# AdaLN block with a gated scan attention and a mixture of experts: attention written out step by step with another order on every engine, and the experts' second product with joined weights

## The chip, the core and the metric

The kernel runs on one core of one Trainium2 chip. The metric is device microseconds of one execution, the median of three runs. Lower is better.

## What is computed

`x` is 4 sequences of 1024 tokens with 256 channels, all float32. Cut to what matters:

```python
mod = silu(c) @ wmod                         # six rows of 256 for each sequence: sa, ca, ga, sb, cb, gb
ga, gb = (kept away from zero by 0.25)
h = layernorm(x) * (1 + ca) + sa
q, v, gate = h @ Wq.T, h @ Wv.T, silu(h @ Wg.T)
state = scan over the tokens: lam * state + v
y = layernorm(q * state) * ln_gamma + ln_beta
x = x + ga * ((y * gate) @ Wo.T)
h = layernorm(x) * (1 + cb) + sb
logits = h @ Wr + br                         # 8 experts, the best 2 of each token, capacity 1229 rows
for each expert e: ye = gelu(rows @ W1[e] + b1[e]) @ W2[e] + b2[e]      # 256 -> 1024 -> 256
x = x + gb * (sum of the two experts' rows, each times its gate)
```

## The kernel before

**Numbers.** Every float32 product is made of three fp32r matmuls: the operands are split in a high part (a cast to fp32r) and a low part (the rest), and high x high, high x low and low x high are added in PSUM (`product`, lines 342 to 344).

**Attention, some 215 us.** The 32 tiles of 128 tokens are taken in 16 groups of two. One group needs, in order: the statistics of x, 1/std, the normalised x, its transpose, the affine h and its high and low part; the values (12 matmuls), the queries (12), the gate (12); the scan (`state`, line 1185) and its product with the queries (`ysb`, line 1198); the transpose of that, its statistics (`st_y`), 1/std (`rs_xy`, `nr_xy` on POOL, lines 389 to 395), the normalised `yn` (line 718), its transpose (line 842), the affine `z` (line 669), times the gate (`zg`, line 1192), high and low part, the output product (12 matmuls, `wohi` and `wolo`), the residual `x1` (line 1237), its statistics, the rows `h2` (three operations a tile on POOL, lines 402, 409, 415), their transpose, and the logits (line 881, added to the bias in `LG`, line 1202).

This is a software pipeline: `step(s)` on every engine holds parts of several groups, and `sweep` calls steps -2 to 3 and 14 to 18 written out and steps 4 to 13 from a hardware loop of two steps. The engines meet only through semaphores, so what counts is the order in each engine's own queue. On TensorE a step is: values of group s, transpose of yn(s-1), queries(s), logits(s-3), transpose of y(s), transpose of x(s+1), gate(s), output product(s-1), transpose of h2(s-2). On VectorE: scan(s), `zg`(s-1), `ysb`(s), logits(s-3), statistics of x(s+2), low part of z(s-1), statistics of y(s), low part of h(s+1), residual(s-1) and its statistics. ScalarE begins a step with z(s-1) and has yn(s) near its end. POOL has 1/std and the six operations of h2(s-2), then 1/std of x(s+2) and y(s).

**Ramp-out and routing, to 229 us.** After the last step VectorE makes h2 of group 15 and the low parts of the first expert's weights (`W1lo`, `W2lo`, lines 1150 and 1155, from casts of ScalarE in the same stretch), picks the two experts of each token (`select`, 26 tiles early and 6 at the end), and computes the gather tables; POOL gathers the first rows.

**Experts, 229 us to the end.** Each of 8 experts has up to 10 tiles of 128 rows, in three chunks of 512, 384 and up to 334 columns. `up` makes 8 blocks of hidden units a chunk (6 matmuls each, PSUM banks 0 to 3 in turn), ScalarE applies gelu (line 772) into one of four `g32` tiles, VectorE casts it to `ghi` (line 1407) and makes `glo` (line 1409). `down` makes the tiles of the chunk before: 24 matmuls of 256 columns each, PSUM banks 4 and 5 in turn. VectorE adds b2 (`yu`, line 1377; this frees the bank), applies the gates (`yb`), and POOL scatter-adds the tile to the output. The third chunk is the spare one: by the expert's load it is computed in full, for two tiles only, or left out. The next expert's weights are split in between on ScalarE and VectorE (lines 780, 787, 1392, 1398).

SP's queue holds the loads and stores: at about 45 us it issues together the zeroing of spare rows, both weights of expert 0 and b2 (1.0 to 1.3 MB each), and then for each group the stores of the gb row, x1 and h2.

## Time and profile before

| | |
|---|---|
| median of 3 runs | 642.5 us (642.27 to 642.72) |
| the profiled execution's own time | 642.07 us |
| its span in the profile | 640.2 us |
| TensorE busy | 576.2 us (90%), 4134 matmuls |
| VectorE busy | 458.0 us (72%) |
| ScalarE busy | 270.8 us (42%) |
| POOL busy | 362.6 us (57%) |
| mean granted TensorE clock | 0.962 |

The profiled execution's own time is 1.9 us above its span; all sums are made against it. PE is TensorE's matmul part and PEld its weight load, DVE is VectorE, ACT ScalarE, POOL GpSimd, SP the queue that issues most DMAs. In a timeline row the columns are start, duration, engine, line, operation, out<-in, count, and in brackets the idle time before it with what ended it. A matmul's duration is its latency; matmuls overlap, so what one costs in a stream is the distance of two starts.

### The profile page before, as it was taken

The numbers are of one execution on the slowest core, as the hardware profiler recorded it, in microseconds if no ns is written. First come the engines' busy times: TensorE is split into PE (matmuls) and PEld (weight loads), VectorE is DVE, ScalarE is ACT, GpSimd is POOL, SyncE is SP. The second block draws the span as 40 slices with busy tenths as digits, with TensorE's granted clock in tenths as the row PEclk, the third lists the DMA queues.
The fourth block names the chain that finished last, engine by engine and source line by source line (L and its number), as shares of the span: only waits on it lengthen the run. The fifth ranks groups of instructions, "written<-read, shape, count | busy, mean of one in ns | idle before, by whom it ended". The sixth has DMA issues, their size and how long they took to land.

```text
span 640.2 us, 12473 instructions
## 1 busy us (share of the span) xinstructions
PE 576.2 (90%) x4134; PEld 544.3 (85%) x4134; DVE 458.0 (72%) x1076; ACT 270.8 (42%) x484; POOL 362.6 (57%) x407
## 2 busy tenths in 40 slices
PE   4877898888966589999999999999999999999994
PEld 2677787888855489989999999999999999998994
DVE  2775777787778968778676769776769776776653
ACT  4354656665552265335234236234236233443210
POOL 6368877787881472654554575644575644452233
PEclk9998999999995799999999999999999999999997
DMA  7379222212123363553473484573484563352223
GB/s 261 117 206 363 78 74 74 98 49 98 67 83 107 93 182 100 119 154 64 86 193 82 76 223 92 105 187 83 77 222 91 106 185 82 67 84 26 26 25 35
DMA packets 54298, 72.67 MB, mean 114 GB/s; under 512 B 9048, under 2 KB 45788, under 8 KB 53984
## 3 DMA queue, kind: packets, MB, share of 16 engines
q0 software_dynamic: 17488, 31.16, 25.2%
q1 hardware_dynamic: 35920, 39.16, 18.8%
q10 hardware_dynamic: 832, 1.58, 0.7%
q8 instruction: 36, 0.59, 0.4%
q14 instruction: 22, 0.18, 0.1%
HBM read 47.84 MB, written 24.04 MB: 112 GB/s over the span
## 4 chain that ended last, share of the span: by engine, by line
PE 57%; DVE 5%; issue 2%; DMA 1%; ACT 0%; DVEq 0%; ACTq 0%; POOL 0%; POOLq 0%
PE psum L342 18%; PE psum L344 18%; PE psum L343 18%; PE psum L968 3%; DVE glo L1409 2%; DVE ghi L1407 1%; DVE W1lo L1392 1%; DMA xg<-token_rows,gidx 1%; DVE yu L1377 0%; ACT hThi L763 0%; DVE hTlo L1359 0%; DVE hTlo L1348 0%; PE psum L977 0%; DVE gs L1371 0%; DVE yb L1381 0%
## 5 line engine op out<-in xcount | busy, mean ns | idle before, releaser
L619 POOL DMA_INDIRECT out<-yb,sidx x77 | 122.1, 1586 | 173.9 <-DVE yb L1381 143.7
L772 ACT ACTIVATE g<-psum,b1c 128x512 f32<-128x512 f32 (+2 forms) x168 | 101.7, 612 | 126.3 <-PE psum L344 121.4
L342 PE MATMUL psum<-W2hi,ghi 128*128 128x256 f32 (+1 forms) x536 | 151.8, 283 | 0.8 <-DVE yu L1377 0.8
L344 PE MATMUL psum<-W2hi,glo 128*128 128x256 f32 (+1 forms) x536 | 151.5, 283 | 0.0
L343 PE MATMUL psum<-W2lo,ghi 128*128 128x256 f32 (+1 forms) x536 | 151.2, 282 | 0.0
L342 PE MATMUL psum<-hThi,W1hi 128*128 128x384 f32 (+3 forms) x344 | 120.2, 349 | 1.6 <-DVE hTlo L1348 1.4
L343 PE MATMUL psum<-hTlo,W1hi 128*128 128x384 f32 (+3 forms) x344 | 117.7, 342 | 0.0
L344 PE MATMUL psum<-hThi,W1lo 128*128 128x384 f32 (+3 forms) x344 | 117.7, 342 | 0.0
L604 POOL DMA_INDIRECT xg<-token_rows,gidx x80 | 90.9, 1137 | 32.4 <-issue 31.8
L1409 DVE TENSOR_TENSOR glo<-g,ghi 128x512 fp32r<-128x512 f32 (+2 forms) x168 | 100.7, 600 | 5.8
L342 PEld LDWEIGHTS psum<-W2hi,ghi 128*128 128x128 f32 (+1 forms) x536 | 101.1, 189 | 1.6 <-DVE yu L1377 1.4
L343 PEld LDWEIGHTS psum<-W2lo,ghi 128*128 128x128 f32 (+1 forms) x536 | 101.2, 189 | 0.2
L344 PEld LDWEIGHTS psum<-W2hi,glo 128*128 128x128 f32 (+1 forms) x536 | 101.0, 188 | 0.0
L1407 DVE CAST ghi<-g 128x512 fp32r<-128x512 f32 (+2 forms) x168 | 65.4, 390 | 26.9 <-ACT g L772 25.5
L1377 DVE TENSOR_TENSOR yu<-psum,b2r 128x256 f32<-128x256 f32 x80 | 33.7, 422 | 70.1 <-PE psum L344 63.6
L342 PEld LDWEIGHTS psum<-hThi,W1hi 128*128 128x128 f32 x344 | 64.9, 189 | 6.3 <-issue 1.8
L344 PEld LDWEIGHTS psum<-hThi,W1lo 128*128 128x128 f32 x344 | 64.8, 188 | 4.8
L343 PEld LDWEIGHTS psum<-hTlo,W1hi 128*128 128x128 f32 x344 | 64.9, 189 | 4.2
L342 PE MATMUL psum<-hhi,whi 128*128 128x256 f32 x192 | 60.0, 313 | 2.2 <-issue 2.2
L343 PE MATMUL psum<-hlo,whi 128*128 128x256 f32 x192 | 55.8, 291 | 0.0
L344 PE MATMUL psum<-hhi,wlo 128*128 128x256 f32 x192 | 55.7, 290 | 0.0
L763 ACT ACTIVATE hThi<-psum 128x384 fp32r<-128x384 f32 (+2 forms) x46 | 20.9, 508 | 81.6 <-PE psum L968 58.2
(184 smaller groups left out, 998.1 us busy)
## 6 DMA issues: line engine op xcount, KB each, us to landing
W1raw<-w SPq DMA_DIRECT2D x8, 1024.0 KB, 5.5
W2raw<-w SPq DMA_DIRECT2D x8, 1024.0 KB, 5.8
X<-x SPq DMA_DIRECT2D x16, 256.0 KB, 2.9
token_rows<-GB SPq DMA_DIRECT2D x16, 256.0 KB, 2.7
out<-x SPq DMA_DIRECT2D x16, 256.0 KB, 2.2
token_rows<-h SPq DMA_DIRECT2D x16, 256.0 KB, 2.5
out<-zeros SPq DMA_DIRECT2D x1, 1280.0 KB, 7.2
xg<-token_rows,gidx POOLq DMA_INDIRECT x80, 3.8
```

What stands on the lines that cost most here:

```text
L342: eng.matmul(dst, lh, rh, start=(i == 0), stop=False)
L343: eng.matmul(dst, lh, rl, start=False, stop=False)
L344: mm = eng.matmul(dst, ll, rh, start=False, stop=(i == n - 1))
L604: pool.indirect_dma_start(out=xg[o][:, t, :], out_offset=None, in_=rows_dram, in_offset=bass.IndirectOffsetOnAxis(ap=gidx[:, e, t:t + 1].b ...
L619: pool.indirect_dma_start(out=out, out_offset=bass.IndirectOffsetOnAxis(ap=sidx[:, e, t:t + 1].bitcast(U32), axis=0), in_=yb[:, t, :], in_ ...
L763: act.activation(hThi[:, k, at(o, c)], psum[:, 6 + k, 0:n], ACT.Copy).then_inc(s_thi, 1)
L772: act.activation(g32[m % NG][:, 0:n], psum[:, m % 4, 0:n], ACT.Gelu_apprx_tanh, bias=b1c[:, e, m:m + 1]).then_inc(s_gelu, 1)
L968: tr = pe.transpose(psum[:, 6 + k, i * P:(i + 1) * P], xg[o][:, t0 + i, k * P:(k + 1) * P], ident[:])
L1377: v.tensor_tensor(u[0:M, :], psum[0:M, 4 + (TILES_BEFORE[c] + i) % 2, 0:D], b2r[0:M, e, :], ALU.add).then_inc(s_yu, 1)
L1392: v.tensor_tensor(W1lo[:, k, :], W1raw[:, k, :], f32(W1hi[:, k, :]), ALU.subtract)\
L1407: v.tensor_copy(ghi[:, m, at(o, c)], g32[m % NG][:, 0:n]).then_inc(s_ghi, 1)
L1409: v.tensor_tensor(glo[:, m, at(o, c)], g32[m % NG][:, 0:n], f32(ghi[:, m, at(o, c)]), ALU.subtract)\
```

## The change

**Attention.** `sweep` and the hardware loop are gone, and all 16 steps are written out in another order. TensorE: values(s), queries(s), transposes of yn(s-1) and x(s+1), logits(s-4), transpose of y(s), gate(s), transpose of h2(s-3), output product(s-1). VectorE: scan(s), `ysb`(s), `zg`(s-1), logits(s-4), statistics of y(s), low part of z(s-1), means, low part of h(s+1), a piece of the first expert's weights (steps 8 to 14), residual(s-1), statistics of x(s+3) and x1(s-1). POOL makes h2(s-3) first and then one 1/std for x(s+2), y(s) and h(s-2) together. SP's big loads are spread over the steps. **Ramp-out.** The last two groups' h2 is made on VectorE by four fused operations a group, the last four groups' logits lie in PSUM banks of their own, 24 tiles are selected early and 8 late, and 19 matmuls whose results nobody reads (`spin_attention`) stand between the last products on TensorE. **Experts.** W2's high and low part lie side by side; `ghi` meets both in one matmul of 512 columns, `glo` meets the high part in one of 256. VectorE adds the two halves in two steps (`yub`, `yu`). The cast to `ghi` is now on ScalarE, one block behind gelu.

```diff
-        W2hi, W2lo = ([sb(f"{n}0", [P, KF, D], F32R)] for n in ("W2hi", "W2lo"))
+        W2hl = [sb("W2hl0", [P, KF, 2, D], F32R)]
...
-            for s in range(-2, 4):
-                step(s, s % 2)
-            with eng.Fori(2, GROUPS // 2 - 1) as i:
-                step(2 * i, 0)
-                step(2 * i + 1, 1)
...
+            for s in range(-2, GROUPS):
+                if has(s - 3):
+                    h2_normed(s - 3)
+                    h2_scaled(s - 3)
+                    h2_shifted(s - 3)
...
+                rstds(s)
...
+                if 12 <= s:
+                    first_w2_lo(s - 12)
...
+            for g in range(GROUPS):
+                store_rows(g)
+                if has(g + 2):
+                    store_x1(g + 2)
...
+                if g == 0:
+                    sp.dma_start(W1raw[:], w1[0].rearrange("(k p) f -> p k f", p=P)).then_inc(s_w1, 16)
+                if g == 2:
+                    sp.dma_start(W2raw[:], w2[0].rearrange("(k p) d -> p k d", p=P)).then_inc(s_w2, 16)
+                if g == 8:
+                    sp.dma_start(b2r[:], b2.partition_broadcast(P)).then_inc(s_b2, 16)
...
+            for s in range(GROUPS):
...
+                values(s)
...
+                queries(s)
+                if has(s - 1):
+                    turn_yn(s - 1)
+                if has(s + 1):
+                    turn_xn(s + 1)
+                if has(s - 4):
+                    logits(s - 4)
+                turn_y(s)
...
+                gates_of(s)
+                if has(s - 3):
+                    turn_h2(s - 3)
...
+                if has(s - 1) and s < GROUPS - 1:
+                    outputs_of(s - 1)
...
+            def gelu_hi(e, o, c, m):
...
+                act.wait_ge(s_gelu, KF * q + m + 1)
+                need(act, s_w2ps, ET * e + TILES_BEFORE[c - 1] if c >= 1 else ET * (e - 1) + TILES_BEFORE[NCH - 1])
+                act.activation(ghi[:, m, at(o, c)], g32[m % NG][:, 0:n], ACT.Copy).then_inc(s_ghi, 1)
...
+                    if m > ms.start:
+                        gelu_hi(e, o, c, m - 1)
+                gelu_hi(e, o, c, ms.stop - 1)
...
-                        product(pe, dst, [(ghi[:, m, cols], glo[:, m, cols], w2h[:, m, :], w2l[:, m, :])
-                                          for m in range(KF)], s_w2ps)
+                        for m in range(KF):
+                            pe.matmul(dst, ghi[:, m, cols], w2[:, m].rearrange("p h d -> p (h d)"),
+                                      start=(m == 0), stop=False)
+                            mm = pe.matmul(dst[:, 0:D], glo[:, m, cols], w2[:, m, 0, :],
+                                           start=False, stop=(m == KF - 1))
+                        mm.then_inc(s_w2ps, 1)
                     else:
-                        pe.matmul(dst[:, 0:8], ghi[:, 0, cols], w2h[:, 0, 0:8], start=True, stop=True)\
+                        pe.matmul(dst, ghi[:, 0, cols], w2[:, 0].rearrange("p h d -> p (h d)"), start=True, stop=True)\
                             .then_inc(s_w2ps, stands_for)
...
+                    v.tensor_tensor(ub[0:M, :], y[:, D:2 * D], b2r[0:M, e, :], ALU.add).then_inc(s_yub, 1)
+                    v.wait_ge(s_yub, T + 1)
+                    v.tensor_tensor(u[0:M, :], y[:, 0:D], ub[0:M, :], ALU.add).then_inc(s_yu, 1)
...
-                    v.wait_ge(s_gelu, KF * q + m + 1)
-                    v.tensor_copy(ghi[:, m, at(o, c)], g32[m % NG][:, 0:n]).then_inc(s_ghi, 1)
                     v.wait_ge(s_ghi, KF * q + m + 1)
```

VectorE in a step of attention, before: one pass of the loop's second half (`zg` is z times gate of the group before, `ysb` the queries times the state, `LG` the logits, `st`/`mv` statistics and means, `x_1` the residual).

```order
L1185 SCALAR_TENSOR_TENSOR state<-lamt,state,psum 128x256 x2
L1192 TENSOR_TENSOR zg<-z,gate 128x512
L1198 TENSOR_TENSOR ysb<-psum,state 128x512
L1202 TENSOR_TENSOR LG<-psum,rb 128x16
L1213 TENSOR_TENSOR zglo<-zg,zghi 128x512
L367 BN_STATS st_y<-psum 128x6 x2
L376 BN_AGGR mv_xy<-st_y 128x2 x2
L1229 TENSOR_TENSOR hlo<-h_1,hhi 128x512
L1237 TENSOR_TENSOR x_1<-X,psum 128x512
```

The same engine and place in the changed kernel, step 8:

```order
L1314 SCALAR_TENSOR_TENSOR state<-lamt,state,psum 128x256 x2
L1323 TENSOR_TENSOR ysb<-psum,state 128x512
L1331 TENSOR_TENSOR zg<-z,gate 128x512
L1358 TENSOR_TENSOR LG<-psum,rb 128x16
L1278 BN_STATS st_y<-psum 128x6 x2
L1338 TENSOR_TENSOR zglo<-zg,zghi 128x512
L1287 BN_AGGR mv<-st_y 128x2 x2
L1345 TENSOR_TENSOR hlo<-h_1,hhi 128x512
L1390 TENSOR_TENSOR W1lo<-W1raw,W1hi 128x512
L1353 TENSOR_TENSOR x_1<-X,psum 128x512
```

`ysb` now stands ahead of `zg`, the statistics of y ahead of the low part of z, and a piece of the first weights ahead of the residual.

ScalarE in the spare chunk of an expert, changed kernel (`g_0` to `g_3` are the four gelu tiles; `hThi` are the next expert's rows). Before, the `ghi` rows stood on VectorE, ahead of each `glo`, and `W1hi` followed the eighth gelu at once.

```order
L821 ACTIVATE hThi<-psum 128x512 x2
...
L838 ACTIVATE g_0<-psum,b1c 128x334
L838 ACTIVATE g_1<-psum,b1c 128x334
L829 ACTIVATE ghi<-g_0 128x334
L838 ACTIVATE g_2<-psum,b1c 128x334
L829 ACTIVATE ghi<-g_1 128x334
L838 ACTIVATE g_3<-psum,b1c 128x334
...
L849 ACTIVATE W1hi<-W1raw 128x1024 x2
```

The casts of `ghi` now stand between the gelus, and the cast of the next W1 comes behind all of them.

## Rows read from the trace of the kernel before

**Rows 1.** Page, part 2: TensorE's busy tenths in 40 slices

```profile
PE   4877898888966589999999999999999999999994
```

**Rows 2.** Busy time by stretch: stretch, its length, PE, PEld, DVE, ACT, POOL, PEclk, DMA share, GB/s

```profile
100.00:120.00 20.00, 17.35 (x145) 16.81 (x144) 15.32 (x41) 12.19 (x25) 15.70 (x27) 1.00 0.23 79
180.00:200.00 20.00, 11.35 (x70) 10.34 (x69) 15.10 (x36) 8.50 (x13) 13.01 (x21) 0.73 0.24 80
370.00:412.00 42.00, 42.00 (x290) 39.98 (x288) 33.42 (x73) 16.51 (x29) 27.74 (x21) 1.00 0.63 145
```

**Rows 3.** Timeline of one step of attention, 98 to 110 us

```profile
100.37 0.66 PE L842 MATMUL psum<-ident,ysb 128*128 128x128 f32 x4 [0.31 <-DVE ysb L1198]
...
102.35 0.76 DVE L367 BATCH_NORM_STATS2 st_y<-psum 128x6 f32<-128x256 f32 x2
...
104.12 0.46 PEld L842 LDWEIGHTS psum<-ident,h 128*128 128x128 f32 x4
...
105.88 0.20 POOL L395 TENSOR_TENSOR nr_xy<-nm_xy,rs_xy 128x4 f32<-128x4 f32 x1
106.11 1.02 ACT L718 ACTIVATE yn<-psum,nr_xy,rs_xy 128x256 f32<-128x256 f32 x2 [2.18 <-POOL nr_xy L395]
...
107.27 0.65 PE L842 MATMUL psum<-ident,yn 128*128 128x128 f32 x4 [1.02 <-ACT yn L718]
...
109.18 0.69 DVE L1192 TENSOR_TENSOR zg<-z,gate 128x512 f32<-128x512 f32 x1 [0.27 <-ACT z L669]
109.19 0.96 PE L881 MATMUL psum<-rw,h2T 128*128 128x8 f32 x8
109.79 0.68 DVE L1198 TENSOR_TENSOR ysb<-psum,state 128x512 f32<-128x512 f32 x1
```

**Rows 4.** The scans (min/median/max ns, first and last start), and VectorE from 50 to 84 us

```profile
L1185 DVE TENSOR_TENSOR_SCAN state<-lamt,state,psum x32: 717/725/748, 19.6 to 177.3; 128x256 f32<-128x256 f32 x32
```

```profile
63.09 0.69 DVE L1237 TENSOR_TENSOR x<-X,psum 128x512 f32<-128x512 f32 x1 [3.42 <-DMA out<-x]
...
76.21 1.39 DVE L1185 TENSOR_TENSOR_SCAN state<-lamt,state,psum 128x256 f32<-128x256 f32 x2 [0.85 <-PE psum L344]
```

**Rows 5.** Group of instructions: busy us, mean ns, idle before; POOL's last operation of h2

```profile
L415 POOL TENSOR_TENSOR h<-xn,MB 128x256 f32<-128x256 f32 x30 | 24.5, 836 | 3.2 <-POOL xn L409 3.0
```

**Rows 6.** Timeline of VectorE in the ramp-out

```profile
179.61 0.69 DVE L1198 TENSOR_TENSOR ysb<-psum,state 128x512 f32<-128x512 f32 x1
...
198.46 0.74 DVE L402 TENSOR_SCALAR xn<-x,nm_h,rs_h 128x256 f32<-128x256 f32 x2 [1.35 <-POOL rs_h L392]
...
202.10 2.35 DVE L1155 TENSOR_TENSOR W2lo<-W2raw,W2hi 128x1024 fp32r<-128x1024 f32 x2
...
207.52 0.21 DVE L1144 TENSOR_TENSOR OH<-rt_sc,rm_i 128x48 bf16<-128x48 f32 x1
```

**Rows 7.** TensorE in an expert's second layer, and ScalarE in a chunk of 512

```profile
519.13 0.28 PE L342 MATMUL psum<-W2hi,ghi 128*128 128x256 f32 x1
...
523.09 0.28 PE L342 MATMUL psum<-W2hi,ghi 128*128 128x256 f32 x1
```

```profile
525.49 0.69 ACT L772 ACTIVATE g<-psum,b1c 128x512 f32<-128x512 f32 x1 [7.58 <-PE psum L344]
...
529.58 0.69 ACT L772 ACTIVATE g<-psum,b1c 128x512 f32<-128x512 f32 x1 [0.67 <-PE psum L344]
```

**Rows 8.** Groups of instructions by shape: busy us, mean ns, idle before

```profile
L342 PE MATMUL psum<-W2hi,ghi 128*128 128x256 f32 x520 | 147.3, 283 | 0.8 <-DVE yu L1377 0.8
L1377 DVE TENSOR_TENSOR yu<-psum,b2r 128x256 f32<-128x256 f32 x72 | 30.4, 423 | 66.2 <-PE psum L344 59.7 <-PE psum L1056 6.4
L772 ACT ACTIVATE g<-psum,b1c 128x334 f32<-128x334 f32 x40 | 21.6, 542 | 8.4 <-PE psum L344 7.4 <-DVE glo L1409 0.7
L763 ACT ACTIVATE hThi<-psum 128x512 fp32r<-128x512 f32 x14 | 7.6, 596 | 81.6 <-PE psum L968 58.2 <-PE psum L1035 23.4
L763 ACT ACTIVATE hThi<-psum 128x334 fp32r<-128x334 f32 x16 | 6.3, 449 | 0.0
```

**Rows 9.** ScalarE in a spare chunk of two tiles

```profile
271.25 2.00 ACT L780 ACTIVATE W1hi<-W1raw 128x1024 fp32r<-128x1024 f32 x2
```

More of the change, by code:

```diff
@@ L397, in h2_rows @@
[L397 to L416 removed]
+        def has(g):
+            return 0 <= g < GROUPS
@@ L590, in _ @@
+            for part in range(2):
+                gate_pairs(part)
             pool.wait_ge(s_gidx, 1)
@@ new lines, in logits, with outputs_of @@
+            def logits(g):
+                pe.wait_ge(s_h2Ts, g + 1)
+                for t in range(TG):
+                    for k in range(KD):
+                        mm = pe.matmul(logits_at(g)[:, t * E:(t + 1) * E], h2T[g % 2][:, k, t * P:(t + 1) * P],
+                                       rw[:, k, :], start=(k == 0), stop=(k == KD - 1))
+                mm.then_inc(s_lg, 1)
+            def outputs_of(g):
+                q, b = g % 2, g // GPB
+                pe.wait_ge(s_zghi, g + 1)
+                pe.wait_ge(s_zglo, g + 1)
+                if g == 0:
+                    pe.wait_ge(s_modrow, 2)
+                need(pe, s_x1, g)
+                pe.wait_ge(s_wo, 3 * (b + 1))
+                for t in range(TG):
+                    ts = slice(t * P, (t + 1) * P)
+                    product(pe, bank(BO)[:, t, :], [(zghi[q][:, k, ts], zglo[q][:, k, ts], wohi[:, b, k, :],
+                                                     wolo[:, b, k, :]) for k in range(KD)],
+                            s_o if t == TG - 1 else None)
@@ L924, in spin @@
+            turn_h2(GROUPS - 1)
+            spin_attention(2)
+            logits(GROUPS - 1)
             def spin(n):
@@ new lines, in means, with x_stats @@
+            def means(n, g):
+                v.wait_ge(s_st[n], TG * g + TG)
+                if g >= 2:
+                    v.wait_ge(s_rs, rstd_done(g - 2 + {"x": -XS, "y": 0, "h": HS}[n]))
+                hold(v)
+                for t in range(TG):
+                    v.bn_aggr(mv[g % 2][:, KIND[n], t, :], st[n][g % 2][:, t, :]).then_inc(s_mv[n], 1)
+            def x_stats(g):
+                v.wait_ge(s_x[g % 2], 16 * (g // 2 + 1))
+                stats("x", g, lambda t: X[:, TG * g + t, :])
@@ new lines, in _ @@
+            for g in range(2):
+                x_stats(g)
+                means("x", g)
+            mod_columns()
+            attn_w_lo()
+            h_lo(0)
+            attention_gate_row()
+            for s in range(GROUPS - 1):
+                states(s)
+                y_product(s)
+                if s == 0:
+                    x_stats(2)
+                    means("x", 2)
+                if has(s - 1):
+                    gated(s - 1)
+                if has(s - 4):
+                    logits_in(s - 4)
+                y_stats(s)
+                if has(s - 1):
+                    z_lo(s - 1)
+                means("y", s)
+                if has(s + 1):
+                    h_lo(s + 1)
+                if s == 1:
+                    other_mod_rows()
+                if 8 <= s < 12:
+                    first_w1_lo((s - 8) // 2, s % 2)
+                if 12 <= s:
+                    first_w2_lo(s - 12)
+                if has(s - 1):
+                    residual(s - 1)
+                if has(s + 3):
+                    x_stats(s + 3)
+                if has(s - 1):
+                    h_stats(s - 1)
+                if has(s + 3):
+                    means("x", s + 3)
+                if has(s - 1):
+                    means("h", s - 1)
@@ new lines, in _ @@
+            states(GROUPS - 1)
+            y_product(GROUPS - 1)
+            logits_in(GROUPS - 5)
+            y_stats(GROUPS - 1)
+            means("y", GROUPS - 1)
+            gated(GROUPS - 2)
+            z_lo(GROUPS - 2)
+            select(GATE_PARTS[0], 0)
+            first_w2_lo(3)
+            gated(GROUPS - 1)
+            residual(GROUPS - 2)
+            z_lo(GROUPS - 1)
+            h_stats(GROUPS - 2)
+            means("h", GROUPS - 2)
+            last_centred(GROUPS - 2)
@@ L1252, in _ @@
+            residual(GROUPS - 1)
+            h_stats(GROUPS - 1)
+            means("h", GROUPS - 1)
+            last_shifted(GROUPS - 2)
+            last_centred(GROUPS - 1)
+            last_shifted(GROUPS - 1)
+            logits_in(GROUPS - 4)
+            logits_in(GROUPS - 3)
+            select(GATE_PARTS[0], 1)
+            logit_delta(GATE_PARTS[0])
+            logits_in(GROUPS - 2)
+            logits_in(GROUPS - 1)
             for k in range(TOPK):
-                select(slice(TA, TILES), k)
```

772 lines of the change are left out of this document (387 added, 385 removed).

## The prediction

> **What bounds the kernel now.** I read the busy slices first, then the busy time of stretches, then the timeline of one step of attention, of the ramp-out and of one expert. The slices [rows 1] show two programs. From about 229 us on TensorE is at 9 in every slice but the last: the experts. Before that it is at 6 to 9 with holes: attention, ramp-out and routing. In a stretch of the experts TensorE is busy for 42.00 of 42 us, and VectorE for 33.4 and ScalarE for 16.5 [rows 2]: there only less work on TensorE helps, and work may move to ScalarE. In steady attention nobody is full: TensorE 17.4, VectorE 15.3, POOL 15.7, ScalarE 12.2 of 20 us [rows 2]. Something that goes round between them sets the step.
>
> It can be read in one step [rows 3]. Follow TensorE: the transpose of y at 100.37; then VectorE's statistics of y from 102.35 and POOL's 1/std, ready at 106.08; yn on ScalarE until 107.13; its transpose at 107.27, after TensorE had waited 1.02 us; z; `zg` at 109.18; and behind `zg` in VectorE's queue `ysb`, until 110.47, on which the next transpose of y hangs. That is a round trip of some 10.1 us, and it holds every step: the 16 groups' scans run from 19.6 us to 176.6 us (the 32nd begins at 177.3, one scan of 0.72 after the 31st) [rows 4]. The sixth group's begins at 76.2, so the last ten steps take 10.05 us each and the first five 11.3; in these VectorE waited 3.42 us for a store of x1 that was queued behind the big loads [rows 4].
>
> TensorE's own work in a step is less: 48 matmuls of 256 columns at 0.12 us (33 starts lie between 519.13 and 523.09 us [rows 7]), which is 5.8; four transposes of 0.46 us, 1.8; the logits, 0.96 [rows 3]. Sum 8.6 us.
>
> **The change, part by part.** All of it is set against the profiled execution, 642.07 us, which lies 0.4 us below the median of the three runs. One execution of the changed kernel should scatter as little, so I take the sum as the median.
>
> *Start.* The first x is normalised before the weights are cast, each product waits only for its own weights' low part, and one row less of the modulation stands on VectorE ahead of the first scan at 19.6 us [rows 4]. The loads at the start remain. No row prices this; I bound it by nothing and by four operations of some 0.7 us, 3 us, and take **-2**, nearer to the upper end, since the reordered operations stand directly before the first scan.
>
> *The steps.* In the new order `ysb`(s) is ahead of `zg`(s-1), and queries(s) ahead of the transpose of yn(s-1). The round trip through z is cut. What is left is a loop of two engines. From the end of one transpose of y: gate product 1.44 (12 x 0.12), transpose of h2 0.46, output product 1.44, some 0.2 until it is seen, residual 0.69, two pairs of statistics at 0.76 and their means, 2.0 together, scans 1.4, `ysb` 0.68, transpose 0.66 [rows 3, 4]. Sum 9.0 us. TensorE's own 8.6 us lie beside it. The loop through POOL is a little looser: statistics of y to 1/std 3.7 (102.35 to 106.08), 0.7 for the low part of z and 0.3 for a third kind in between, yn 1.0, then the transposes of yn and x, the logits and the transpose of y, 2.5: 8.2. POOL loses one of its two 1/std and has h2 ahead of the joined one, six operations of some 0.84 us [rows 5], 5.0; it begins when the last 1/std ends and should be over when the next means arrive. The pieces of the first weights (0.7 us in each of seven steps on VectorE) fit in the wait for the output product, where VectorE would otherwise stand; if that wait were gone they would cost 7 x 0.7 = 5 us. ScalarE's casts of them, 1.0 us each in four steps, have more room (12.2 of 20 us). SP's loads of 1 MB now lie two to six steps apart, so the 3.42 us wait should not come back. The loop's branches go too. I take 9.2 us a step, 0.2 above the loop for semaphores, and apply it to the early steps as well, since they lack h2 and logits but have the modulation rows. 15 x 9.2 = 138 against 157.0: **-19.0**. Ends: 8.7 (TensorE alone) gives -26.5, the old 10.05 gives -6.
>
> *To the last `ysb`.* It ended 3.7 us after the last scan began (176.6 to 180.3 [rows 4, 6]); now it needs 1.4 + 0.68. **-1.5**.
>
> *Ramp-out.* From the last `ysb` to the last chosen expert VectorE takes 27.4 us (180.3 to 207.7 [rows 6]). Moved out of it are 4.7 us of low parts of weights, of which only 0.7 remains, and part of which stood in the wait for the last logits and was covered (W1's two pieces cost as much as W2's, 2.35). h2 of the last two groups takes two fused operations a tile, half of them while POOL makes 1/std, where VectorE waited 1.35 us. The output product and logits of the last group run at 0.73 of the clock [rows 2]; the spins should hold it up. Against this, the second selection of 24 tiles now stands between the last h2 and the last logits, and by my count outlasts their way over TensorE and ScalarE by 1 us. Laid out by hand the stretch takes 23 us: **-4.5**, between 0 (the spins, 19 of 0.23 to 0.43 us, are on the path) and -7. After that the counts, tables and first gather are the same chain on VectorE. The 1/(1+e) of the gates is cut in two, so the first part can begin early.
>
> *Experts, TensorE.* A matmul of 256 columns costs 0.120 us, one of 512 costs 0.227 (gelu starts at 525.49 and 529.58 are three blocks of six matmuls apart, 4.09 / 18 [rows 7]). Three of 256 cost 0.360, the pair 0.347. That is 0.0128 us for each of 536 triples (520 whole ones [rows 8] and 16 of 78 rows): **-6.9**. The seven matmuls that stand for tiles left out grow from 8 columns to 512: +1.2. Below, nothing saved; above, twice as much if the weight load were the limit, which no row shows.
>
> The Trainium skill, "TensorE: Matmul & The Clock Gate", section "Back-to-back issue gap", gives N/2.4 + 2.5 ns for a warm stream. By it a triple would save only 2.5 ns, 1.3 us in all, and the time would be some 5.5 us above mine. The rows speak against it: 0.120 us is 13 ns above 256/2.4.
>
> *Experts, VectorE and ScalarE.* VectorE loses 168 casts and gains 80 additions of 0.42 us [rows 8]. Per output tile it has then `yub`, `yu`, `yb` and a piece of W2, 2.0 us, against 2.8 of TensorE. On ScalarE a block of 512 columns costs 0.69 + 0.60 less an overlap of 0.1 to 0.2, against 1.36 on TensorE [rows 7, 8]; the new wait for `s_w2ps` in front of each cast is for a product that stands ahead of the current one in TensorE's queue, so the gelu behind it is not held. The spare chunk with two tiles is tight: TensorE needs 0.72 us a block, ScalarE 0.54 + 0.45 less 0.2 = 0.79, and the cast of the next W1 (2.0 us) now comes behind all eight, where it ran beside VectorE's work before [rows 9]. Counted from the first gelu at 266.5, the eight blocks end near 273.0, W1hi at 275.0, W1lo's second half (1.2) near 276.3, the gates and the two additions near 277.5, 0.9 us later than the `yu` of now, which was just in time (0.8 us of waits in all [rows 8]). Three experts: +2.7. The last tiles have one addition more: +0.4. Together **-2.6** for the experts.
>
> Sum: -2 - 19.0 - 1.5 - 4.5 - 2.6 = -29.6, so 612.5; I write 612.
>
> **The rivals.**
> *A. The loop through POOL still sets the step.* For it: POOL is the second busiest, and three means must arrive before one 1/std. Against: its loop has 0.8 us less by the sum. The step would be 9.9: +10.5, 622.5.
> *B. TensorE is the only limit*, and all waits vanish in the ramp-out too: 15 x 0.5 + 2.5 less, 602.
> *C. The experts gain nothing.* Either the pair costs nearly what the triple did (+5.5 to +6.9, 618 to 619; this is where the first page's rule leads), or ScalarE's queue is too full with gelu, cast, rows and both weights. If the four banks don't cover its lag, each spare and each 384 block costs the difference 0.1 to 0.3 us: +6 to +8, 620. For it: the waits of gelu on VectorE's `glo` exist already [rows 8]. The Trainium skill, "ScalarE: Activation LUTs", section "Rules for kernel authors", sends plain elementwise work to VectorE; by that rule the cast is better where it was. The row agrees that it costs 0.60 us on ScalarE, but ScalarE has the room.
> *D. Slower than before.* POOL's h2 of a step, 5.0 us [rows 5], comes into the loop. It is ahead of 1/std in POOL's queue; if it begins only when the step's means are there (because its buffers, or the transpose of the h2 before, come late), the loop is 8.2 + 5.0, some 13 us. 15 x 3.8 = 57 more: 669. It decides from 11.2 us a step on (612 + 30). Against: h2(s-3) waits for nothing of step s.
> That the change does nothing for the step would need another round trip of 10 us; I found none.
>
> **How the numbers follow.** Mine 0.64, A 0.12, B 0.12, C 0.08, D 0.04. The range 602 to 623 reaches from B to A and takes in C and the ends of the start, the ramp-out and the product; D and about a tenth in the tails are left out. A measurement of this kernel tells 0.2%, 1.3 us, from no change. Faster 0.95, the same 0.01, slower 0.04.
>
> **What would show it.** Scans about 9.2 us apart, `ysb` right behind its scan, TensorE waiting briefly for `ysb` and no longer for yn. First scan near 17.5, last `ysb` near 157, first rows gathered near 201. In an expert matmuls of 512 and 256 columns with starts 0.227 and 0.120 apart, and short waits of TensorE for `yu` behind the spare chunk. I am wrong if steps stay near 10, if W1lo's pieces stand before a waiting TensorE, or if TensorE waits for gelu.

## The result, and the profile after

The changed kernel takes 615.12 us (614.71 to 617.35) where the kernel before took 642.38 in the same comparison: ratio 0.957, 95% interval 0.9555 to 0.959. The profiled execution took 614.71 us with a span of 612.9. Cut at the same four events in both traces (start of the first scan, end of the last `ysb`, end of the last chosen expert `OH`, start of the first `hTlo`), it reads:

| stretch | before | after | difference | forecast |
|---|---|---|---|---|
| to the first scan | 19.62 | 19.26 | -0.4 | -2 |
| first scan to the end of the last `ysb` | 160.68 | 137.80 | -22.9 | -20.5 |
| to the last `OH` | 27.43 | 24.03 | -3.4 | -4.5 |
| to the first `hTlo` (routing) | 22.18 | 21.44 | -0.7 | 0 |
| to the end (experts) | 410.29 | 410.37 | +0.1 | -2.6 |

So nearly the whole gain is attention and ramp-out; the experts, over half of the time, were edited and moved by nothing. A last row like this scatters: in four more profiles whose experts have the same code (experiments 7 to 10) it reads 409.7 to 409.9, so half a microsecond there tells nothing.

The page, TensorE's busy tenths, against [rows 1]. Of attention's 7s and 8s most are 9s now; the 5 is the routing:

```profile
PE   4878999999895899999999999999999999999993
```

Busy time by stretch, columns as in [rows 2]:

```profile
100.00:120.00 20.00, 19.48 (x168) 18.99 (x167) 18.38 (x50) 14.58 (x28) 16.06 (x25) 1.00 0.26 87
163.00:175.00 12.00, 10.27 (x63) 8.79 (x62) 10.53 (x25) 2.85 (x5) 5.75 (x8) 0.86 0.42 143
370.00:412.00 42.00, 41.27 (x243) 36.53 (x242) 29.84 (x61) 23.70 (x50) 28.59 (x20) 1.00 0.65 139
```

In steady attention TensorE went from 17.35 to 19.48 of 20 us: it is nearly full. In the experts the opposite happened: 42.00 of 42 became 41.27. Work left TensorE, and waits came in.

One step of attention, timeline of all engines (start, duration, engine, line, operation, out<-in, count, wait), to be held against [rows 3]:

```profile
101.72 0.20 POOL L540 TENSOR_TENSOR nr<-nm,rs 128x4 f32<-128x4 f32 x1
101.96 1.02 ACT L685 ACTIVATE yn<-psum,nr,rs 128x256 f32<-128x256 f32 x2 [1.19 <-POOL nr L540]
...
102.94 1.36 DVE L1314 TENSOR_TENSOR_SCAN state<-lamt,state,psum 128x256 f32<-128x256 f32 x2
103.22 0.60 PE L908 MATMUL psum<-ident,yn 128*128 128x128 f32 x4
...
104.01 0.66 PE L908 MATMUL psum<-ident,xn 128*128 128x128 f32 x4 [0.20 <-ACT xn L676]
104.39 0.69 DVE L1323 TENSOR_TENSOR ysb<-psum,state 128x512 f32<-128x512 f32 x1
...
104.81 1.88 POOL L567 TENSOR_TENSOR h<-xn,MB 128x256 f32<-128x256 f32 x2 [0.17 <-POOL xn L557]
...
105.00 1.09 DVE L1331 TENSOR_TENSOR zg<-z,gate 128x512 f32<-128x512 f32 x1
105.32 0.63 PE L908 MATMUL psum<-ident,ysb 128*128 128x128 f32 x4
...
106.09 0.74 DVE L1278 BATCH_NORM_STATS2 st_y<-psum 128x6 f32<-128x256 f32 x2
...
107.91 0.41 POOL L531 TENSOR_SCALAR ve<-mv 128x6 f32<-128x6 f32 x1 [1.22 <-issue]
...
110.43 0.20 POOL L540 TENSOR_TENSOR nr<-nm,rs 128x4 f32<-128x4 f32 x1
...
111.58 1.36 DVE L1314 TENSOR_TENSOR_SCAN state<-lamt,state,psum 128x256 f32<-128x256 f32 x2
```

`ysb` follows its scan, `zg` comes behind it, and the transpose of yn no longer waits for yn (it waited 1.02 us). A short wait is left in each steady step, 0.20 to 0.32 us, for xn, which ScalarE makes right behind yn and so behind POOL's 1/std (`nr`). From 102.94 to 111.58 is 8.64 us. The first steps are not like this: the scans of the first four groups start at 19.26, 26.59, 39.54 and 48.36; between the second and third, 12.95 us, VectorE makes the rest of the modulation rows.

An expert's boundary, timeline of VectorE, ScalarE and TensorE (for each matmul row one of a pair):

```profile
243.13 0.40 PE L1170 MATMUL psum<-W2hl,ghi 128*128 128x512 f32 x1
...
245.06 2.04 ACT L849 ACTIVATE W1hi<-W1raw 128x1024 fp32r<-128x1024 f32 x2
...
246.19 2.36 DVE L1610 TENSOR_TENSOR W1lo<-W1raw,W1hi 128x1024 fp32r<-128x1024 f32 x2 [0.40 <-ACT W1hi L849]
...
248.73 0.42 DVE L1594 TENSOR_TENSOR yub<-psum,b2r 128x256 f32<-128x256 f32 x1
249.18 0.42 DVE L1596 TENSOR_TENSOR yu<-psum,yub 128x256 f32<-128x256 f32 x1
249.64 0.48 DVE L1599 SCALAR_TENSOR_TENSOR yb<-yu,gs,xg 128x256 f32<-128x256 f32 x1
249.66 0.50 PE L1170 MATMUL psum<-W2hl,ghi 128*128 128x512 f32 x1 [0.72 <-DVE yu L1596]
```

The first tile of the middle chunk is ready in PSUM near 246.1 us, but VectorE makes `W1lo` first. The third tile needs the first one's bank, so TensorE waits for `yu`. Two parts of the page show it, the shares of the engines in the chain that ended last and the group of the second layer, to be held against [rows 8]:

```profile
PE 55%; DVE 9%; ACT 5%; issue 4%; DMA 1%; POOL 0%; ACTq 0%; DVEq 0%; POOLq 0%
...
L1170 PE MATMUL psum<-W2hl,ghi 128*128 128x512 f32 (+1 forms) x536 | 189.7, 395 | 3.1 <-DVE yu L1596 3.1
```

To separate work from waits I added up the distances from each start to the next in the second layer, and took out what exceeds the usual distance by 0.1 us or more. Before: 195.8 us, of which 2.4 are such gaps. After: 195.4, of which 6.1. So the matmuls themselves became 4.2 us shorter (stand-ins included), and waits ate 3.7 of it. VectorE and ScalarE have 14% of the chain; with the move of experiment 4 they have 7%, and TensorE 66. The waits stand at all seven boundaries and end at 249.7, 302.2, 349.6, 397.7, 445.1, 494.2 and 551.4 us; one more, at 268.2, stands in the one spare chunk that is left out.

### The profile page after: what moved, and what is told of

The parts are those of the page before. It is cut to its first block, busy times and chain, and to the rows that moved or that the text cites. A ratio compares the mean times of both kernels' runs of the same rounds, so it can differ in the third digit from the quotient of the medians.

```text
span 612.9 us, 10961 instructions
## 1 busy us (share of the span) xinstructions
PE 566.5 (92%) x3620; PEld 508.2 (83%) x3621; DVE 431.4 (70%) x992; ACT 337.6 (55%) x656; POOL 345.0 (56%) x360
## 4 chain that ended last, share of the span: by engine, by line
PE 55%; DVE 9%; ACT 5%; issue 4%; DMA 1%; POOL 0%; ACTq 0%; DVEq 0%; POOLq 0%
PE psum L1170 16%; PE psum L339 9%; PE psum L341 9%; PE psum L340 9%; PE psum L1172 8%; PE psum L1084 3%; DVE W1lo L1610 2%; ACT ghi L829 2%; ACT g L838 2%; DVE yu L1596 1%; DMA xg<-token_rows,gidx 1%; DVE yub L1594 1%; DVE ohlo L1509 1%; ACT W1hi L849 1%; PE psum L964 1%
## 5 line engine op out<-in xcount | busy, mean ns | idle before, releaser
L633 POOL DMA_INDIRECT out<-yb,sidx x77 | 126.3, 1640 | 170.5 <-DVE yb L1599 127.2
L1170 PE MATMUL psum<-W2hl,ghi 128*128 128x512 f32 (+1 forms) x536 | 189.7, 395 | 3.1 <-DVE yu L1596 3.1
L1625 DVE TENSOR_TENSOR glo<-g,ghi 128x512 fp32r<-128x512 f32 (+2 forms) x168 | 96.7, 596 | 87.1 <-ACT ghi L829 86.9
L1172 PE MATMUL psum<-W2hl,glo 128*128 128x256 f32 (+1 forms) x536 | 150.0, 280 | 0.0
L1170 PEld LDWEIGHTS psum<-W2hl,ghi 128*128 128x128 f32 (+1 forms) x536 | 99.8, 186 | 28.5 <-DVE yu L1596 5.4
L1172 PEld LDWEIGHTS psum<-W2hl,glo 128*128 128x128 f32 (+1 forms) x536 | 100.2, 187 | 0.2
L829 ACT ACTIVATE ghi<-g 128x512 fp32r<-128x512 f32 (+2 forms) x168 | 89.3, 556 | 0.0
L1594 DVE TENSOR_TENSOR yub<-psum,b2r 128x256 f32<-128x256 f32 x80 | 33.6, 420 | 41.7 <-PE psum L1172 41.6
L1599 DVE SCALAR_TENSOR_TENSOR yb<-yu,gs,xg 128x256 f32<-128x256 f32 x80 | 39.4, 492 | 2.8
L339 PEld LDWEIGHTS psum<-hhi,whi 128*128 128x128 f32 x192 | 37.1, 193 | 2.9 <-issue 2.9
```

What stands on the lines that cost most here:

```text
L339: eng.matmul(dst, lh, rh, start=(i == 0), stop=False)
L633: pool.indirect_dma_start(out=out, out_offset=bass.IndirectOffsetOnAxis(ap=sidx[:, e, t:t + 1].bitcast(U32), axis=0), in_=yb[:, t, :], in_ ...
L829: act.activation(ghi[:, m, at(o, c)], g32[m % NG][:, 0:n], ACT.Copy).then_inc(s_ghi, 1)
L1170: pe.matmul(dst, ghi[:, m, cols], w2[:, m].rearrange("p h d -> p (h d)"), start=(m == 0), stop=False)
L1172: mm = pe.matmul(dst[:, 0:D], glo[:, m, cols], w2[:, m, 0, :], start=False, stop=(m == KF - 1))
L1594: v.tensor_tensor(ub[0:M, :], y[:, D:2 * D], b2r[0:M, e, :], ALU.add).then_inc(s_yub, 1)
```

## The experiments

Twelve kernels were run. Each is a change of one part; ratios are to the kernel before, measured on the same chip, and the stretches are those of the table above.

**1 to 3. Which half of the experts' edit costs what.** First the attention alone: the expert layer as before, on the changed attention.

```diff
-                        for m in range(KF):
-                            pe.matmul(dst, ghi[:, m, cols], w2[:, m].rearrange("p h d -> p (h d)"),
...
+                        product(pe, dst, [(ghi[:, m, cols], glo[:, m, cols], w2[:, m, 0, :], w2[:, m, 1, :])
+                                          for m in range(KF)], s_w2ps)
...
-                    v.tensor_tensor(ub[0:M, :], y[:, D:2 * D], b2r[0:M, e, :], ALU.add).then_inc(s_yub, 1)
-                    v.wait_ge(s_yub, T + 1)
-                    v.tensor_tensor(u[0:M, :], y[:, 0:D], ub[0:M, :], ALU.add).then_inc(s_yu, 1)
+                    v.tensor_tensor(u[0:M, :], y[:, 0:D], b2r[0:M, e, :], ALU.add).then_inc(s_yu, 1)
...
-                    if m > ms.start:
-                        gelu_hi(e, o, c, m - 1)
-                gelu_hi(e, o, c, ms.stop - 1)
...
+                    v.tensor_copy(ghi[:, m, at(o, c)], g32[m % NG][:, 0:n]).then_inc(s_ghi, 1)
```

> The changed attention and ramp-out with the expert layer of before (three matmuls of 256 columns, the casts of gelu's output on VectorE, one addition per output tile). Theory 1, from the two traces: the expert layer as a whole gained nothing (410.3 us before, 410.4 after from the first low part of rows to the end), so this kernel takes as long as the changed one: 615.0, within 0.7. Theory 2, the term of my prediction (the experts' edits are worth 2.6 us and the loss lies elsewhere, in the clock or in what the attention leaves behind): 617.7.

614.72 us, ratio 0.9564 (0.9547 to 0.9581); the experts took 410.3 us. Theory 1 holds: without any of the experts' edits the kernel is as fast. Then each half alone (the casts back on VectorE; the three matmuls back):

> The changed kernel with the casts back on VectorE; the joined weights and the second addition stay. Theory 1 (the matmuls gain 5.2 us by their starts, 192.7 less 4.8 of waits against 194.6 less 1.5, and the waits of TensorE for yu, 4.8 us, come from the cast of W1 standing behind the casts on ScalarE): W1's cast is early again and most of the waits go, 611 to 613, TensorE idle before L1170 under 1.5 us. Theory 2 (the second addition on VectorE makes yu late, and ScalarE's casts only relieved it): VectorE gets 168 casts of 0.27 to 0.4 us more and the waits grow, 617 to 620.

> The changed kernel with three matmuls of 256 columns and one addition, the casts on ScalarE. Both theories lose the pair's 5.2 us and win back the 1.2 us of the wide stand-in matmuls: 619.1 if nothing else moves. Theory 1 (the cast of W1 is late because of ScalarE's casts): the waits for yu stay, less the 0.4 us of one addition each and less what the slower matmuls cover, 617 to 619, above the changed kernel. Theory 2 (the second addition is the cause): the waits go altogether, 615 to 616.

Joined weights with casts on VectorE: 616.22 us, ratio 0.9593 (0.9569 to 0.9617), experts 411.9 us, gaps 7.8 us. Three matmuls with casts on ScalarE: 615.09 us, ratio 0.956 (0.9537 to 0.9584), experts 410.0 us, gaps 2.2 us. This is against theory 1: with ScalarE's casts but without the second addition the gaps are those of the kernel before, and with the casts away they grow. The joined matmul makes TensorE reach the third tile sooner and the second addition makes `yu` later; the place of W1's cast is not it. Theory 2's reason stands, though its 617 to 620 for the kernel with joined weights was too high (616.22); its 615 to 616 for the three matmuls was met.

**4. The move on VectorE.** The output of one tile is taken ahead of `W1lo`.

```diff
-                        if not last:
-                            w1_lo(e + 1)
-                        outputs(e, o, 1)
+                        outputs(e, o, 1, None if last else w1_lo_after_first)
+            def w1_lo_after_first(e, piece):
+                if piece == 0:
+                    w1_lo(e)
```

> One move on VectorE: the output of the first tile of the middle chunk is taken before W1's low part is made, not after it. Theory 1 (TensorE waits because yu of that tile stands behind W1lo in VectorE's queue): six to seven waits of some 0.6 to 0.8 us go, 615.1 - 4 = 611.1, and TensorE's idle time before L1170 drops from 3.1 us to under 0.5. Rival: the wait moves one tile on, since W1lo (2.4 us) then holds back the next tile's yu, and TensorE waits there or for W1lo itself: 614.5 to 616.

609.57 us, ratio 0.948 (0.9457 to 0.9503); the experts took 404.8 us, 5.5 less, and the gaps fell to 1.3 us, all in the one spare chunk that is left out. VectorE's timeline at the same boundary, and the page's group:

```profile
246.19 0.42 DVE L1594 TENSOR_TENSOR yub<-psum,b2r 128x256 f32<-128x256 f32 x1
246.65 0.42 DVE L1596 TENSOR_TENSOR yu<-psum,yub 128x256 f32<-128x256 f32 x1
247.11 0.49 DVE L1599 SCALAR_TENSOR_TENSOR yb<-yu,gs,xg 128x256 f32<-128x256 f32 x1
247.51 2.35 DVE L1610 TENSOR_TENSOR W1lo<-W1raw,W1hi 128x1024 fp32r<-128x1024 f32 x2
249.78 0.42 DVE L1594 TENSOR_TENSOR yub<-psum,b2r 128x256 f32<-128x256 f32 x1
```

```profile
L1170 PE MATMUL psum<-W2hl,ghi 128*128 128x512 f32 (+1 forms) x536 | 188.5, 394 | 0.0
```

`yu` is ready at 247.07 in place of 249.60, and 3.1 us of idle time became 0.0. The next tile's output, at 249.78, is in time.

**5 and 6. The same move without the edits.** Is the move the gain, or does it set the edits' gain free?

> The changed attention, the expert layer of before, and the first tile's output ahead of W1's low part. Theory A (the joined weights are worth their 4.2 us of starts, 193.5 to 189.3, and the move alone only takes away what waits there are, 2.3 us): 614.7 - 2 = 612.7, some 3 us above the joined kernel with the same move (609.6). Theory B (the whole gain is the move; joined weights and casts are worth nothing even with it): 609.6.

> Joined weights and the move, but the casts of gelu's output on VectorE. Theory A (VectorE is then too full: besides the waits behind W1lo it was late for two more tiles, 1.27 us each at 377 and 474 us, which the move doesn't touch): 609.6 + 2 = 611.6, with at least two waits for yu over 1 us left. Theory B (the casts on ScalarE bring nothing): 609.6.

Old experts with the move: 614.19 us against 643.58, ratio 0.9554 (0.9536 to 0.9573), experts 408.8 us. Joined, casts on VectorE, with the move: 612.27, ratio 0.9505 (0.9487 to 0.9523), experts 407.7 us, gaps 3.6 us with the two of 1.25 us at 378.9 and 474.3 still there. Both are nearer to theory A, the first 1.5 us above its number. The experts' stretch in one table:

| experts, us | `W1lo` first | one tile's output first |
|---|---|---|
| before's form | 410.3 | 408.8 |
| three matmuls, casts on ScalarE | 410.0 | not run |
| joined, casts on VectorE | 411.9 | 407.7 |
| joined, casts on ScalarE (the change) | 410.4 | 404.8 |

With the move, joining is worth 1.1 us and ScalarE's casts 2.9 more; without it neither shows. The move alone is worth 1.5, and all of it together 5.5. Each cell is one profile and scatters by half a microsecond, so the 1.1 is the least certain of these.

**7. What made the step short.** `zg` ahead of `ysb` again, nothing else:

```diff
                 states(s)
+                if has(s - 1):
+                    gated(s - 1)
                 y_product(s)
...
-                if has(s - 1):
-                    gated(s - 1)
```

> In the attention's steps zg of the group before stands ahead of ysb again on VectorE; the order on TensorE and all else is the changed kernel's. Theory A (the cut of the round trip through z is what made the step short): ysb waits for z again, 1.3 to 1.9 us per step since z ends some 0.5 us after the scan and zg takes 0.7 to 1.1 us; TensorE covers little of it (it is busy for 19.5 of 20 us), the step grows from 8.7 to about 10, 15 x 1.3 = 20 us, 635. Theory B (POOL's joined 1/std and the reordered matmuls did it, and the place of zg matters little): 615 to 618.

635.23 us, ratio 0.9872 (0.9856 to 0.9888); first scan to last `ysb` 155.9 us, 18.1 more than the changed kernel. Theory A, near its number. In this kernel's VectorE timeline the wait is back:

```profile
104.05 1.36 DVE L1314 TENSOR_TENSOR_SCAN state<-lamt,state,psum 128x256 f32<-128x256 f32 x2
...
106.02 0.80 DVE L1331 TENSOR_TENSOR zg<-z,gate 128x512 f32<-128x512 f32 x1 [0.62 <-ACT z L696]
106.75 0.68 DVE L1323 TENSOR_TENSOR ysb<-psum,state 128x512 f32<-128x512 f32 x1
...
113.79 1.35 DVE L1314 TENSOR_TENSOR_SCAN state<-lamt,state,psum 128x256 f32<-128x256 f32 x2
```

9.74 us from scan to scan here, 10.2 on the mean of all 15. Taken back in the changed kernel, one swap on one queue costs 18 of the 22.9 us. The joined 1/std, TensorE's new order and the spread loads share the other 5, which no run splits. The swap alone on the kernel before was not run; it needn't bring 18 there, since TensorE's order is another.

**8. What bounds the step now.** Two idle matmuls of 512 columns ahead of each transpose of xn:

```diff
                 need(pe, s_h32, KD * g)
+                if g > 0:
+                    spin_attention(2, BX)
                 turn(bank(BX), xn[g % 2], g % 2).then_inc(s_xT, 1)
```

> Two matmuls of 512 columns that nobody reads, 0.46 us, stand in each of 15 steps on TensorE ahead of the transpose of xn. Theory A (TensorE's own work sets the steps now, 8.6 of 8.7 us): 15 x 0.46 = 6.9 us longer, 622.0. Theory B (the prediction's loop of 9.0 us through the residual, the scan and ysb sets them, and TensorE's 8.6 us lie beside it with 0.4 to spare): 15 x 0.06 = 1 us, 616.

618.54 us, ratio 0.9609 (0.9593 to 0.9626), 2.3 us longer by the ratios, between the two. The scans tell why:

```profile
105.98 1.36 DVE L1316 TENSOR_TENSOR_SCAN state<-lamt,state,psum 128x256 f32<-128x256 f32 x2
115.07 1.35 DVE L1316 TENSOR_TENSOR_SCAN state<-lamt,state,psum 128x256 f32<-128x256 f32 x2
124.15 1.36 DVE L1316 TENSOR_TENSOR_SCAN state<-lamt,state,psum 128x256 f32<-128x256 f32 x2
```

In the steady steps 9.08 us, 0.4 more than 8.69 (102.94 to 137.70 in four): most of the 0.46 went through. So the prediction's loop through the residual and the scan, of which the place of these matmuls is no part, does not set the step. But that doesn't yet make TensorE's own work the bound, for the wait for xn is still there. The weight load of the first idle matmul has 0.35 us of it, where that of the transpose of xn had 0.43 in the changed kernel:

```profile
106.97 0.30 PEld L988 LDWEIGHTS psum<-whi 128*128 128x128 f32 x2 [0.35 <-ACT xn L676]
...
109.45 0.76 DVE L1280 BATCH_NORM_STATS2 st_y<-psum 128x6 f32<-128x256 f32 x2 [0.32 <-PE psum L908]
```

The trace shows a loop that closes, rival A's through POOL: statistics of y to 1/std takes 4.5 us (106.09 to 110.63 in the changed kernel), yn, xn, their transposes, the logits and the transpose of y 4.0 (101.92 to 105.95), and 0.14 lie between. In each of its links the engine waits for the one before or has just finished what stands ahead. The idle matmuls stand in this loop too, and lengthen it by 0.46 less what the statistics of y had spare. By this reading of the trace it sets the steady step at 8.7 us, with TensorE's own work, 8.4 without the wait, close behind; no run made POOL's part shorter by itself. The first three distances (6.82, 12.99, 8.55 us against 7.33, 12.95, 8.82) did not grow: there another wait is the bound. In all, the stretch grew by 3.3 of 6.9 us.

**9. The start.** In the changed kernel TensorE's first product waits for wm, the modulation's matrix:

```profile
9.13 3.54 PE L892 MATMUL psum<-sct,wm 128*128 128x4 f32 x16 [9.13 <-DMA wm<-wmod]
```

In ten profiles with this order of loads and this start that product began at 9.1 to 11.2 us, in the kernel before at 8.37. I moved wm's load ahead of the small ones:

```diff
-            act.dma_start(lamraw[:], beta_ch).then_inc(s_beta, 16)
-            act.dma_start(ct[:], cT).then_inc(s_beta, 16)
             act.dma_start(wm[:, :, 0:2 * D], wmod_k[:, :, 0:2 * D]).then_inc(s_mod_in, 16)
+            act.dma_start(ct[:], cT).then_inc(s_beta, 16)
+            act.dma_start(lamraw[:], beta_ch).then_inc(s_beta, 16)
```

> The first part of the modulation's matrix (wm) is loaded before the two small loads instead of behind them; all else is the changed kernel's. In all eight profiles so far of kernels with the changed attention the first scan starts 10.13 to 10.15 us after wm's landing (9.13 to 11.20 us after the start), where the kernel before had wm at 8.1. Theory A (its place in the queue, 0.9 us later and behind the load of the attention's weights on the other queue, made it late): wm lands near 8.2 again, the first scan is near 18.3, and the kernel is 1 to 2.5 us faster, 613 to 614.5. Theory B (the landing is set by the bytes of all loads together and scatters): first scan 19.3 to 21, no change.

616.05 us, ratio 0.9558 (0.9533 to 0.9583): no change, first scan at 21.18. By the time alone theory B has it, but the landing of wm says otherwise. The load's row, issue to landing in the last column, in the changed kernel (issued at 1.74 us) and in this one (issued at 0.80):

```profile
wm<-wmod ACTq DMA_DIRECT2D x1, 512.0 KB, 7.3
```

```profile
wm<-wmod ACTq DMA_DIRECT2D x1, 512.0 KB, 4.9
```

wm landed at 5.7 us, not at 9.0, and in the first kernel of experiment 11 at 5.7 again. So its place did make it late, as theory A says, and the gain was lost because the edit made another input of the same product late, `sct`, the silu of c. ScalarE's timeline:

```profile
9.23 0.20 ACT L666 ACTIVATE lam<-lamraw 128x2 f32<-128x2 f32 x1 [5.13 <-DMA lamraw<-beta_ch]
9.46 1.28 ACT L667 ACT_TABLE_LOAD   x1
...
10.75 0.21 ACT L667 ACTIVATE sct<-ct 128x8 f32<-128x8 f32 x1
```

A load of 1 KB, issued behind the 512 KB of wm, arrived near 9.2 us, where it had arrived before 4.4. ScalarE waits for both small loads, and a function's table (1.28 us) and `sct` come behind. Here the product began only at 11.01, released by `sct`:

```profile
11.01 3.57 PE L892 MATMUL psum<-sct,wm 128*128 128x4 f32 x16 [11.01 <-ACT sct L667]
```

An order in which wm and the small loads are all early was not run.

**10. The ramp-out's spins.** All nineteen `spin_attention` matmuls left out:

> The nineteen matmuls of the ramp-out that nobody reads are left out. Theory A (they hold up TensorE's clock, and the last output product and the transposes of h2 are on the path): the product of 12 matmuls and two transposes and logits run at 0.21 in place of 0.12 to 0.21 us a matmul, up to 1.5 us longer, 616 to 617. Theory B (the clock falls in that stretch with them too, 1.00 to 0.74 of full speed, and VectorE holds the path): within 0.7 of the changed kernel. Rival C (they stand ahead of the transposes): 0.5 to 1 faster.

617.51 us, ratio 0.9585 (0.9558 to 0.9611). The ramp-out took 26.1 us, 2.0 more than the changed kernel (24.0); the eleven other profiles with the spins have 22.8 to 24.4, so they are worth 1.7 to 3.3. Its busy time by stretch shows the granted clock (the third number from the end) at 0.66 from 163 to 169 us, where the changed kernel kept 0.88, and at 0.51 from 175 to 181, where it had 0.74:

```profile
163.00:169.00 6.00, 4.56 (x26) 4.52 (x27) 5.81 (x9) 2.70 (x6) 4.53 (x6) 0.66 0.16 54
175.00:181.00 6.00, 4.68 (x21) 4.28 (x21) 3.29 (x13) 2.98 (x5) 0.00 (x0) 0.51 0.87 237
```

Theory A, somewhat above its 1.5 us. By the whole run's time alone the intervals overlap; the stretch is what shows it.

**11 and 12. Together.** The move, narrow stand-in matmuls, and first the other order of loads, then in its place a TensorE that is kept busy from 1.9 us on:

> Three edits together on the changed kernel: the first tile's output ahead of W1's low part, wm's load first, and the matmuls that stand for tiles left out 8 columns wide again. If they add: 609.6 from the first, less 1 to 2.5 for the load, less up to 1.2 for the seven stand-ins: 607, between 606 and 609. If the load brings nothing: 608.5 to 609.5.

```diff
-            mod_columns()
             pe.wait_ge(s_pc, 4)
+            for _ in range(22):
+                pe.matmul(psum[:, BN, 0:P], ident[:], ident[:], start=True, stop=True)
+            mod_columns()
             turn_xn(0)
...
+            pe.wait_ge(s_whi, 3)
+            spin_attention(3, BN)
```

> The changed kernel with the first tile's output ahead of W1's low part, stand-in matmuls 8 columns wide, the changed order of loads kept, and TensorE kept busy before the first scan: 22 transposes of the identity that nobody reads while it waits for wm, and 3 matmuls of 512 columns while it waits for the first rows. In nine profiles with the changed attention in which TensorE had pauses there, its first 12 products started 0.21 us apart and the first scan 10.14 us after wm's product began; in the one in which it had run without a pause from 11.1 us on (the kernel with three edits) they started 0.11 us apart and the scan came 8.9 us after. Theory A (the low clock costs the start 1.2 us): 8.9 us again, so with the move on VectorE (609.6 to 610) and the narrow stand-ins (up to 1.2) 607.5, ratio to the kernel before 0.945. Theory B (16 matmuls of 4 columns let the clock fall again): 10.1 us, ratio 0.947.

The first: 610.32 us, ratio 0.9467 (0.944 to 0.9493); the load brought nothing, as in experiment 9 (`sct` at 10.80 us). But its first products stood 0.11 us apart in place of 0.21. TensorE had run nearly without a pause since 11.1 us; that alone was not enough, for in experiment 9 it ran the same way from 11.0 us on and the products stood 0.21 apart. The second kernel keeps it busy for longer: **606.8 us** (606.58 to 607.87), ratio 0.9461 (0.9448 to 0.9474), the lowest of the study, by less than the intervals. Its timeline of TensorE and VectorE in the start:

```profile
1.93 7.88 PE L991 MATMUL psum<-ident 128*128 128x128 f32 x44 [1.93 <-POOL state L471]
10.71 1.92 PE L892 MATMUL psum<-sct,wm 128*128 128x4 f32 x16 [0.89 <-DMA wm<-wmod]
...
15.82 0.35 PE L339 MATMUL psum<-hhi,whi 128*128 128x256 f32 x1 [0.52 <-DVE hlo L1349]
...
17.51 1.39 DVE L1318 TENSOR_TENSOR_SCAN state<-lamt,state,psum 128x256 f32<-128x256 f32 x2
```

wm's product takes 1.92 us, not 3.54, and the first scan comes 6.8 us after it begins, not 10.1: 3.3 us, more than the 1.2 of theory A, since the transposes and the product with wm were faster too. In this run wm itself came 1.6 us later than in the changed kernel's. Against the move alone (0.948) the ratio's gain lies within the intervals; the stretch to the first scan, 17.51 against 19.64 us, shows it.

## Why the prediction was right, and where it was not

It said 612.0 us within 602 to 623; 615.12 was measured, on the right side and in the range, 3.1 above. That it came so near is in part luck: attention gained 2.4 us more than forecast, and start, ramp-out and experts together 5.4 less.

- *The round trip through z* was right. It was read from one step [rows 3], and experiment 7, which brings only `zg` ahead of `ysb` back, lost 18 of the 22.9 us.
- *The loop of 9.0 us that should replace it* was not the one that set the step: the steady step is 8.7, and experiment 8 lengthened it at a place that is not in that loop. What closes is the loop through POOL, sized at 8.2. Its part from statistics to 1/std was right (4.5 against 3.7 + 1.0); from there to the end of the transpose of y I had 3.5 and it took 4.0, because xn stands behind yn on ScalarE and I had left it out. TensorE was forecast to wait for `ysb` and waits for xn. So rival A had the loop and not its 9.9 us, and rival B had nearly the time of a step, but not TensorE as the only limit. The total came out near because the early steps, to which I gave the same 9.2, hold one of 12.95 us. All 15 took 135.6 us where 138 was forecast, 157.0 before.
- *The start* failed: -2 forecast, -0.4 measured. I counted operations on VectorE and ScalarE; the bound is TensorE's first product, which waits for wm, and TensorE's slow matmuls behind it. From that product to the first scan the change did save 1.1 us (11.25 to 10.14). But it put wm's load one place further back, where wm lands at 9.0 to 11.1 us, 2 us apart from run to run; put first it landed at 5.7 (experiment 9). The -0.4 is luck of one profile: in the nine others with this start the first scan came at 19.4 to 21.3 us, in most of them later than the 19.6 of before. Experiment 12 shows the slow matmuls as 3.3 us.
- *The ramp-out* was near: -4.5 forecast, -3.4 measured. The spins were worth some 2 us (experiment 10) but don't hold the clock for certain. In five of the profiles with this ramp-out it took 22.8 us, in the kernel with the attention alone with the clock at 1.00 throughout, and in the others with spins 23.8 to 24.4; in the changed kernel's own the clock was 0.86 from 163 to 175 us. The second selection, which I feared, was done 0.7 us before the last logits.
- *The experts* failed: -2.6 forecast, +0.1 measured. The pair was sized at 0.347 us and stand-ins at +1.2, together -5.7; by the starts it was -4.2: a pair takes 0.350 on the average, and the wide stand-ins cost 1.0 (experiment 11 made them narrow again). The Trainium skill, "TensorE: Matmul & The Clock Gate", section "Back-to-back issue gap", gives the formula that the prediction cites for an isolated matmul; by it a triple would save 2.5 ns, and it saved 10. The larger miss is the waits. I had placed one only behind the spare chunk of three experts, +2.7 with W1's cast as its cause. They came at all seven boundaries, +3.7 in all, and the cast was not the cause: experiments 1 to 4 show it to be the second addition together with `W1lo`'s place ahead of the first tile's output. I had written that `yu` was just in time before, from 0.8 us of waits [rows 8]. One addition more is 0.46 us, and two tiles of eight pairs bring TensorE there 0.16 us sooner: 0.6 us, which at three boundaries came on top of a wait and at four, as I read it, ate up a margin of some 0.35 (waits of 0.22 to 0.28 us are left there). I had that sum in hand and applied it to the spare chunks alone.

That gains and waits cancelled to 0.1 us is rival C's outcome for the experts, by a mechanism that it didn't name.

## What to carry to other kernels

When the bounding engine gets faster, look at what it reaches sooner: a wait that was zero with a margin of 0.3 us comes back as soon as its engine saves that much, and a move of one item in a neighbour's queue may be worth more than the saving. Swap two items of a queue by themselves before crediting a rewrite: one such swap, taken back, cost 18 of 22.9 us here, and another brought 5.5 us once the rest was in place, 1.5 without it. A busy share of 97% does not name the bound: look for what the last 3% wait for. And cut two traces at common events; it shows an edit that came to nothing which the total hides.

## What the runs showed of the hardware

- VectorE's `zg` (two operands from SBUF) took 0.743 us on the mean before and 1.022 after, though its form is the same. It now runs beside POOL's h2. Alone it takes 0.69, as at 158.91 us in the ramp-out with no product on POOL; at 164.28, beside POOL's products, 1.14. `ysb`, one operand of which is in PSUM, kept its 0.69 us. The Trainium skill, "SBUF — State Buffer", section "SBUF: two separate sides", says that VectorE operations with two SBUF inputs and POOL's share a port pair that one of them holds for a whole instruction; the trace agrees with it: `zg` took 1.09 us at 105.00 beside a POOL product that had begun at 104.81, and POOL's next product took 1.19 us, where it takes 0.73 alone. In the steady steps this can cost little: the statistics of y begin as `zg` ends, at 106.09, 0.14 us after their transpose.
- In the changed kernel the matmuls behind TensorE's wait of 1.41 us at 167.3 us start 0.21 us apart, those ahead of it 0.11; in the kernel with the attention alone the same wait, 1.42 us, left them at 0.11 and the granted clock at 1.00. So that gap alone does not decide it, and the ramp-out's 22.8 or 24.3 us go with it.
- In the start the products stand 0.21 us apart until 20.7 us, the distance of the lower level, though the granted clock of 14 to 20 us reads 1.00. There the distance of two starts is to be believed. Kept busy, TensorE had them 0.12 apart from 15.8 us on, and 16 matmuls of 4 columns took 1.92 us in place of 3.54: even those with hardly any columns pay for the lower clock.
